# A quantized product with a low-rank layer beside it: two low-rank units at other places of the loop, and another order of the preparation

### What does this kernel compute?

```python
xn = layernorm(x)
# s: a low-rank recurrent layer on xn
xn1 = layernorm(xn) * gamma + beta
h = scan(xn1 @ W_in + b_in, sigmoid(decay_logit))   # rank 8, along the sequence
s1 = xn + h @ W_out + b_out + xn1 * D_skip
hf = relu((layernorm(s1) * gamma + beta) @ W_down + b_down)   # rank 32
s = s1 + hf @ W_up + b_up
# g: a dense layer with 8-bit fake quantization per row of xn, per column of K, of b, and of the result
y = relu(fake_quant(xn) @ fake_quant(K) + fake_quant(b))
g = silu(fake_quant(y))
out = x + s * g
```

### What does the change do?

In the loop, `p_half(i, 3, 1)` stands directly behind `p_half(i, 3, 0)`, and the transpose of the hidden row behind both. `v_hfa` and `p_up` of tile i are put into the next iteration: `v_hfa` behind the row maximum, `p_up` behind the first half of the next tile's first quarter. (Tile 0's own calls, in iteration 1, stay where they were.) In the preparation the order of turns, loads and small pieces is another:

```diff
-        turns = [..., "k12", "z1", "k13", "i1", "k14", "k15"]
+        turns = [..., "k12", "k13", "z1", "k14", "i1", "k15"]
...
-        for n in range(2, 12):
+        for n in range(2, 13):
             load_k(n)
+        load_x(1)
         (wo_st, be_st, sk_st, wu_st loads)
-        load_x(1)
-        for n in range(12, 16):
+        for n in range(13, 16):
             load_k(n)
...
         step(2)
+        g_piece("bw")
         s_quant_x(0)
         step(3, 3)
         g_z(0)
         step(4, 4)
-        g_piece("bw")
+        v_bws()
         v_decay()
         bias_scaled()
         step(5, 5)
         g_piece("gd")
-        v_bws()
         p_sums()
         step(6, 6)
+        g_piece("scaled")
         v_sums()
         step(7, 7)
-        g_piece("scaled")
...
         g_piece("copies")
+        step(10, 10)
+        s_rows(1)
+        s_bias(0, 1)
+        step(11, 11)
+        g_piece("wcat")
+        p_half(0, 1, 0)
+        p_half(0, 1, 1)
+        step(12, 12)
         v_stats(1, 0)
         v_stats(1, 1)
         v_mean(1)
-        step(10, 10)
-        s_rows(1)
-        g_piece("wout")
-        s_bias(0, 1)
-        step(11, 11)
+        v_evac(0, 0)
+        step(13, 13)
+        k_rows(2)
         g_norm(1)
-        p_half(0, 1, 0)
-        p_half(0, 1, 1)
-        step(12, 12)
-        g_piece("wcat")
-        step(13, 13)
         s_center(1)
-        k_rows(2)
-        v_evac(0, 0)
-        v_amax(1)
+        step(14, 14)
         g_z(1)
-        step(14, 14)
-        s_quant_x(1)
         s_rows(2)
         s_bias(0, 2)
+        v_evac(0, 1)
+        v_amax(1)
+        step(15, 15)
+        g_piece("wout")
         g_piece("wup")
-        v_evac(0, 1)
         p_wg()
-        step(15, 15)
+        s_quant_x(1)
+        p_half(0, 2, 0)
+        k_rows(3)
+        step(16)
+        v_wg()
         g_piece("diag0")
-        v_wg()
-        p_half(0, 2, 0)
-        step(16)
         p_half(0, 2, 1)
+        step(17)
         g_piece("diag4")
-        k_rows(3)
-        step(17)
         g_piece("diag8")
...
         for i in range(1, NCH + 1):
             v_evac(i - 1, 3)
             v_ymax(i - 1)
+            if i > 1:
+                v_hfa(i - 1)
             s_gate(i - 1)
             if m:
                 p_half(i, 0, 0)
+            if i > 1:
+                p_up(i - 1)
+            if m:
                 p_low(i)
...
             if m:
                 p_half(i, 3, 0)
                 v_hidden(i)
+                p_half(i, 3, 1)
                 p_hfT(i)
-                v_hfa(i)
-                p_half(i, 3, 1)
-                p_up(i)
```

More of the change, by code:

```diff
@@ L339, in build_nc @@
         by_pool = (4, 7, 10, 13)
-        turns = ["k0", "k1", "k2", "i0", "k3", "k4", "z0", "k5", "k6", "k7", "k8", "k9", "k10", "k11", "k12", "z1", "k13", "i1",
-                 "k14", "k15"]
+        turns = ["k0", "k1", "k2", "i0", "k3", "k4", "z0", "k5", "k6", "k7", "k8", "k9", "k10", "k11", "k12", "k13", "z1", "k14",
+                 "i1", "k15"]
         def turn(m):
@@ L410, in p_px_init @@
                 P.put(lambda e, q=q: e.matmul(px[:, 512 * q:512 * (q + 1)], onesb[:], kq[:, 0:512], start=True, stop=True,
-                                              skip_group_check=True), f"C_k14_{q}" if q < 2 else f"C_k15_{q - 2}",
+                                              skip_group_check=True), f"C_i1_{q}" if q < 2 else f"C_k15_{q - 2}",
                       mark=f"px_init{q}")
```

### What did one profiled run look like?

The page is one execution under the profiler, slowest core; times in us unless marked ns, Lnnn a source line. Parts: engine busy times, 40 slices in busy tenths (PEclk is TensorE's granted clock), DMA queues, the critical chain, the costliest instruction groups (busy, mean ns, idle before and its releaser), DMA issues.

```text
span 657.0 us, 10544 instructions; the slowest of 8 cores (654.9 to 657.0 us)
## 1 busy us (share of the span) xinstructions
PE 583.3 (89%) x3818; PEld 290.0 (44%) x3818; DVE 522.3 (80%) x1144; ACT 526.3 (80%) x492; POOL 398.4 (61%) x652
## 2 busy tenths in 40 slices
PE   0466588999999999999999999999999999999990
PEld 0464454444444444444444444444444444444440
DVE  2997736888888888888888888888888888888742
ACT  2866778788888889888888888888888888889762
POOL 2466843666666666666666666666666666666532
PEclk9997688999999999999999999999999999999996
DMA  8999121677666676776666676686667666666511
GB/s 244 337 336 339 48 89 33 178 188 189 184 184 146 186 198 186 193 193 175 169 175 178 182 183 191 192 193 192 194 177 184 188 166 168 205 172 185 129 65 64
DMA packets 137093, 117.87 MB, mean 179 GB/s; under 512 B 126160, under 2 KB 126160, under 8 KB 126800
## 3 DMA queue, kind: packets, MB, share of 16 engines
q1 hardware_dynamic: 137040, 117.19, 63.8%
HBM read 52.17 MB, written 33.55 MB: 130 GB/s over the span
## 4 chain that ended last, share of the span: by engine, by line
DVE 47%; ACT 23%; PE 15%; issue 6%; DMA 5%; POOL 4%; SPq 0%; POOLq 0%; DVEq 0%
PE py L501 12%; DVE t L509 10%; DVE g L620 9%; ACT g L524 9%; ACT q L523 9%; DVE t L428 9%; DVE spare L478 7%; DVE haug L567 4%; ACT py L486 3%; DMA g<-L_ffn_kernelT 2%; DMA x<-L_attn_x 2%; DVE h L564 2%; DVE kst L319 2%; PE pt L604 2%; DVE st L432 1%
## 5 line engine op out<-in xcount | busy, mean ns | idle before, releaser
L501 PE MATMUL py<-kq,ixT 128*128 128x512 bf16 x2048 | 473.5, 382 | 3.2 <-ACT py L486 3.2
L501 PEld LDWEIGHTS py<-kq,ixT 128*128 128x128 bf16 x2048 | 193.5, 99 | 237.5 <-issue 23.9
L626 POOL TENSOR_TENSOR x<-x,g 128x512 f32<-128x512 f32 x128 | 172.3, 1377 | 127.0 <-DVE g L620 127.0
L486 ACT ACTIVATE py<-brow,st 128x512 f32<-128x512 f32 x128 | 87.9, 687 | 76.3 <-DVE st L509 75.7
L509 DVE CUSTOM_DVE_ANT_0 t<-py,sc_bc,st 128x512 f32<-128x512 f32 x96 | 71.0, 740 | 46.8 <-PE py L501 46.8
L428 DVE BATCH_NORM_STATS2 t<-x 128x6 f32<-128x512 f32 x128 | 81.2, 675 | 6.6 <-DMA x<-L_attn_x 6.6
L620 DVE TENSOR_TENSOR g<-px,g 128x512 f32<-128x512 f32 x128 | 79.5, 683 | 6.2 <-ACT g L524 4.1
L530 ACT ACTIVATE px<-xc,ln 128x512 f32<-128x512 f32 x128 | 80.4, 673 | 0.2
L465 DVE TENSOR_REDUCE st<-xc 128x1 f32<-128x2048 f32 x32 | 72.9, 2277 | 6.0 <-ACT xc L459 6.0
L450 POOL TENSOR_SCALAR zix<-xc,ln 128x2048 bf16<-128x2048 f32 x32 | 65.4, 2045 | 3.9 <-POOL ln L446 0.3
L523 ACT ACTIVATE q<-t,st 128x2048 uint8<-128x2048 f32 x32 | 63.6, 1988 | 4.9 <-DVE st L519 4.9
(11 more groups left out here) (151 smaller groups left out, 560.1 us busy)
## 6 DMA issues: line engine op xcount, KB each, us to landing
x<-L_attn_x SPq DMA_DIRECT2D x32, 1024.0 KB, 5.4
out<-x SPq DMA_DIRECT2D x32, 1024.0 KB, 4.9
x<-L_ffn_kernelT SPq DMA_DIRECT2D x7, 1024.0 KB, 12.4
g<-L_ffn_kernelT SPq DMA_DIRECT2D x3, 1024.0 KB, 16.4
t<-L_ffn_kernelT SPq DMA_DIRECT2D x2, 1024.0 KB, 16.1
xc<-L_ffn_kernelT SPq DMA_DIRECT2D x2, 1024.0 KB, 17.1
spare<-L_ffn_kernelT SPq DMA_DIRECT2D x2, 1024.0 KB, 19.4
cst<-c_small SPq DMA_DIRECT2D x1, 512.0 KB, 11.7
```

What stands on the lines that cost most here:

```text
L486: S.put(lambda e: e.activation(py[q % 2][:], brow[:, 512 * q:512 * (q + 1)], AF.Identity, bias=0.0, scale=st[:, 5:6]), f"inv0_{c}", f"brow ...
L501: P.put(lambda e, j=j: e.matmul(bank[:], ixT[c % 2][:, 128 * j:128 * (j + 1)], kq[:, D * j + 512 * q:D * j + 512 * (q + 1)], start=False, ...
L626: G.put(lambda e, q=q: e.tensor_tensor(x_t[c % 4][:, 512 * q:512 * (q + 1)], x_t[c % 4][:, 512 * q:512 * (q + 1)], g_t[:, 512 * q:512 * (q ...
```

### How fast was the old version?

| what | value |
|---|---|
| time, median of 3 runs | 657.97 us (657.78 to 658.84) |
| the profiled execution: its own time, and its span | 658.52 us, 657.0 us |
| busy share of the span | TensorE 89%, VectorE 80%, ScalarE 80%, GpSimd 61% |
| granted TensorE clock, mean of each core | 0.957 to 0.979 |
| chain that ended last, by engine | VectorE 47%, ScalarE 23%, TensorE 15% |

### What was predicted before the run?

The prediction took a loop of waits through VectorE's hidden row and TensorE's transpose to set the 17.22 us tile, with TensorE the limit afterwards. Sum: 657.97 - 10.75 (loop) - 3 (preparation) = 644.2 us, range 637 to 652.

### What happened to the run time?

New time over old: 0.9652, so faster.

The changed kernel takes 635.39 us (median; before 658.12 us beside it), a ratio of 0.9652, 95% interval 0.9633 to 0.967: 22.7 us or 3.5% faster. The predicted 644.2 us and its range of 637 to 652 us are both above it. The medians here are over all executions; without the few that fell into the chip's slower state (one or both dies at a lower granted clock), which the ratios and intervals leave out, the changed kernel has 635.34 us, and its version with plain copies, 636.18 us further down, has 635.71 us.

A forecast was written before the change was run, and what follows sets the result against it.

The forecast's parts named there:

- TensorE sits 0.31 us idle: Steady tile, before the hidden row's transpose: TensorE was said to idle 0.31 us waiting for VectorE's row.
- Quarter 3's evacuation comes 0.47 us earlier: Steady tile: quarter 3 would run through from 312.15, not restart at 312.62, so its evacuation comes 0.47 us earlier.
- the moved transpose gives 0.33 us of it back: Next tile's first quarter: the transpose now stands before it, so about 0.33 of the 0.47 us is lost again.
- 0.31 to 0.37 us a tile: Steady loop: forecast gain per tile, over 31 tiles 10 to 11.5 us.
- TensorE, near 16.9 us, becomes the limit: Steady tile after the change: TensorE's busy time, near 16.9 us, was to set the tile's time.
- The late evacuation and up projection do no harm: Next tile: VectorE's 0.35 us ends well before quarter 3's second half; up projection (0.61) moves behind the first half.
- 3 us from the preparation: Before the loop: VectorE's 4.35 us and ScalarE's 8.02 us idle, mostly overlapped with turns and slow clock, counted as 3 us.
- The way to the other side: Later z1 turn and constants pile up on GpSimd (+4 us), TensorE switches once more, saving nothing: 662 us; slower 0.08.

### Why the direction of the prediction was right and its size wrong

**The main cause.** Before, TensorE came to the transpose of the hidden row while GpSimd (behind ScalarE's sum of squares) and VectorE were still making that row, and the ready second half of quarter 3 stood behind it. The Trainium skill, "TensorE: Matmul & The Clock Gate", section "Step-by-step: what each phase is for", says that matmuls stay in program order and only weight loads are pulled ahead. The trace agrees: the half's bias had been written by about 309.2 us, and its matmuls started at 312.62. This delay sat in the loop that sets the tile's time. With the wait alone taken away, and the transpose left in its place, the kernel took 641.4 us, 16.2 us less than the 657.7 us of its base. With the whole change of the loop and the old preparation it took 637.7 us, 20.0 us less; with only the transpose put back into its old place, the changed kernel went from 636.2 to 655.6 us. (These runs and the others told here have plain copies in place of the transposing transfers, which moves the time by less than 0.2%.)

**"TensorE sits 0.31 us idle": the step that failed, by size.** This figure counts from the modelled end of the last matmul. Sixteen matmuls are listed with 3.63 us, but where nothing holds TensorE up the next instruction starts 3.46 us after the first of them; in the kernel before it started after 3.94 us. The loss is 0.48 us. After the wait, the matmul behind the transpose started 0.16 us after it, in an unbroken stream 0.11 us: another 0.05 us. Together 0.53 us, and the run without the wait gained 0.52 us a tile. The section named above also says that the end of one matmul overlaps the start of the next and that only an isolated one pays for it; by that the listed end of a stream is no time at which the engine becomes free, and the two traces agree, by 3.63 against 3.46 us.

**Quarter 3's evacuation comes 0.47 us earlier, and the moved transpose gives 0.33 us of it back: failed, too.** The 0.47 us counts from the start of the hidden row at 312.15; without any wait TensorE would have started the second half at 308.52 + 3.46 = 311.98. The two figures also leave 0.14 us, not the 0.31 to 0.37 us a tile that were forecast; those are near the room that the listed busy time leaves, 17.22 - 16.90 = 0.32 us. For the 0.33 us, the listed duration of 0.27 to 0.33 us is again one with its tail. In the changed kernel the next matmul starts 0.11 us after the transpose. So moving it costs the next tile's first quarter 0.11 us, and takes 0.11 us out of the stretch that ends in the evacuation of quarter 3. From the start of the 24 or 16 + 8 matmuls to that evacuation it was 6.03 us before (308.52 to 314.55) and is 5.39 us now (297.92 to 303.31). The difference of 0.64 us is the whole change of the period, from 17.22 to 16.58 us. TensorE's rows give the same sum: 0.53 us at the hidden row and about 0.11 us behind ScalarE's bias and seeds, where TensorE came too early before and does not now.

**"TensorE, near 16.9 us, becomes the limit": right in kind, wrong in number.** It does run without a gap now, and the chain that ended last is 81% TensorE, but at 16.58 us. The 16.64 to 16.90 us of busy time before were read as work; they contained the tails, among them 0.17 us under the wait for the hidden row. So TensorE sets the 16.58 us, but another limit lies close behind: ScalarE's bias for quarter 2 is ready only about 0.10 us before TensorE needs it (294.75 against 294.85), and with the wait for the hidden row alone taken away that bias still held the tile at 16.68 us. This is read from rows; no kernel was run that shortens ScalarE's share.

**The late evacuation and up projection do no harm: right.** VectorE's 0.35 us for the transposed row behind quarter 3's evacuation, and the up projection behind the next tile's first half, left no wait in the steady tile. They are also needed: with the transpose moved and both kept at the tile's end, the kernel took 653.4 us against 636.2, as TensorE waited 0.54 us for the row and the evacuation stood behind it.

**3 us from the preparation: more than the metric shows, but not refuted.** With only the loop changed the kernel took 637.7 us, with the preparation as well 636.2 us: 1.5 us, and 1.8 us by the ratios to the kernel before, with an interval of about 1.4 us to either side. VectorE no longer idles 4.35 us and ScalarE no longer 8.02 us there, but in the new order TensorE idles 5.46 us for a small copy that VectorE makes late, and VectorE 7.62 us for the turns behind it. What those cost was not tested. The core in the middle did gain about 3 us (median span 635.1 us with the loop alone, 632.0 us with both, in the profiled executions), but the metric is the slowest core, which went from 636.2 to 633.9 us, as the cores now lie further apart. So the loop carried the error of the forecast: it gave 20 us where 10 to 11.5 were forecast.

**The way to the other side** (constants piling up on GpSimd, one more switch on TensorE with nothing saved: 662 us) did not come true. The switch behind the up projection costs what it cost before: 305.05 to 305.58 us now, 314.45 to 314.99 then.

### What carries over to other kernels?

An in-order engine should not meet a small operation with a late input while a long ready one stands behind it; put the small one behind the long one, and its consumers far enough on that they don't meet the same wait. Size a stall on TensorE by start-to-start times against the same instructions in an unbroken stream, not by the idle time shown: ends of matmuls hide part of it. Do the same before calling TensorE full: a tile of 17.22 us with TensorE listed as busy for 16.90 still held 0.64 us of delay.

### What did the runs show of the hardware?

A 128x512 bf16 matmul in an unbroken stream, each with its own weight load, takes 0.216 us from start to start at a granted clock of 1.00 (5.19 us for 24). The Trainium skill, "TensorE: Matmul & The Clock Gate", section "Back-to-back issue gap", gives about 216 ns for what it calls the isolated gap and about 131 ns for a sustained stream of such pairs; the stream here runs at the first figure, and no run here shows the second.

A float32 transpose of 128x128, listed with 0.27 us, holds the stream for 0.11 us.

Replacing 60 transposing transfers with plain copies cut the packets from 137093 to 20933 and moved the time by less than 0.2%. The lines of the page of before with plain copies, and then of the kernel before:

```profile
DMA packets 20933, 117.87 MB, mean 180 GB/s; under 512 B 2320, under 2 KB 2320, under 8 KB 10640
```

```profile
DMA packets 137093, 117.87 MB, mean 179 GB/s; under 512 B 126160, under 2 KB 126160, under 8 KB 126800
```
